# Fused SSM and mixture-of-experts kernel: two of four B products of each unit of the last batch move to TensorE

**Profile.** One profiled execution on the slowest core, in us unless ns is written; L12 is line 12 of the kernel. 1 busy time (PEld: TensorE's weight loads), 2 busy tenths in 40 slices (PEclk: granted clock), 3 DMA queues, 4 the chain that ended last, 5 costly groups with the idle time before them and its releaser, 6 DMA issues. The chain is left out here.

```text
span 533.2 us, 7038 instructions
## 1 busy us (share of the span) xinstructions
PE 441.3 (83%) x2192; PEld 322.3 (60%) x2192; DVE 495.0 (93%) x474; ACT 372.6 (70%) x806; POOL 423.3 (79%) x221
## 2 busy tenths in 40 slices
PE   6989998789889999988994868988778645776896
PEld 5858666556656667655653655866657534765664
DVE  3779879999989999899999999999999999999994
ACT  1463756767987856576898966769988756885550
POOL 1025648999966658899977999997889999999992
PEclk9985999999999999999997999999998886868998
DMA  8628502565427990437006710002003512000003
GB/s 275 257 86 323 206 0 100 210 236 167 168 101 297 309 361 31 139 138 252 26 2 247 246 41 0 21 20 80 1 22 98 219 35 85 20 1 0 21 1 98
DMA packets 21332, 65.85 MB, mean 124 GB/s; under 512 B 2768, under 2 KB 3024, under 8 KB 19120
## 3 DMA queue, kind: packets, MB, share of 16 engines
q1 hardware_dynamic: 18192, 56.50, 30.3%
q0 software_dynamic: 2256, 8.13, 4.2%
q10 hardware_dynamic: 848, 0.79, 0.5%
HBM read 53.22 MB, written 12.19 MB: 123 GB/s over the span
## 5 line engine op out<-in xcount | busy, mean ns | idle before, releaser
L519 POOL TENSOR_TENSOR st<-st,cb 128x1024 f32<-128x1024 f32 x127 | 298.0, 2365 | 41.0 <-DVE st L830 31.9
L830 DVE TENSOR_TENSOR_SCAN st<-dA,st 128x1024 f32<-128x1024 f32 x128 | 290.2, 2277 | 4.3 <-ACT dA L620 4.0
L620 ACT ACTIVATE dA<-dl,ch 128x255 f32<-128x255 f32 x512 | 212.6, 465 | 64.5 <-DVE st L830 64.0
L1048 PE MATMUL yp<-cst,st 128*128 128x128 f32 x1024 | 137.6, 288 | 22.6 <-POOL st L519 22.6
L1048 PEld LDWEIGHTS yp<-cst,st 128*128 128x128 f32 x1024 | 123.5, 150 | 36.4 <-POOL st L519 29.5
L819 DVE TENSOR_TENSOR st<-wp,bb 128x1024 f32<-128x1024 f32 x104 | 124.8, 1200 | 2.5 <-DMA bb<-bc_by_state 1.2
L1045 PE MATMUL mp<-wg,xnt 128*128 128x512 f32 x128 | 60.1, 615 | 4.8 <-DVE ur L864 2.3
L1045 PE MATMUL mp<-shared,yd 128*128 128x256 f32 (+1 forms) x224 | 61.7, 429 | 1.1 <-DVE gt L1029 0.8
L1045 PE MATMUL mp<-shared,xgt 128*128 128x512 f32 x120 | 54.5, 597 | 2.8 <-DVE yr L1021 2.3
L510 POOL TENSOR_TENSOR st<-wsb,bb 128x1024 f32<-128x1024 f32 x24 | 56.8, 2367 | 0.0
L1045 PE MATMUL mp<-xnt,wu 128*128 128x256 f32 x224 | 50.5, 380 | 1.6 <-DVE fg L1029 1.6
(11 more groups left out here) (124 smaller groups left out, 400.6 us busy)
## 6 DMA issues: line engine op xcount, KB each, us to landing
shared<-in_exp_w SPq DMA_DIRECT2D x15, 1024.0 KB, 5.2
cb<-bc_by_state SPq DMA_DIRECT2D x16, 512.0 KB, 6.6
bb<-bc_by_state SPq DMA_DIRECT2D x15, 512.0 KB, 4.8
tokens_by_expert<-xr POOLq DMA_DIRECT2D x1, 3840.0 KB, 12.9
xg<-tokens_by_expert SPq DMA_DIRECT2D x15, 256.0 KB, 5.8
ebr<-in_exp_b SPq DMA_DIRECT2D x15, 256.0 KB, 6.0
expert_rows<-yr SPq DMA_DIRECT2D x15, 256.0 KB, 2.0
shared<-in_x SPq DMA_DIRECT2D x8, 256.0 KB, 8.4
```

Of the source, the lines that this page charges most:

```text
L519: nc.gpsimd.tensor_tensor(st[:, q % R_STATE, :], st[:, q % R_STATE, :], cb[:, c * CW:(c + 1) * CW], ALU.mult).then_inc(cm_done, 1)
L620: last = nc.scalar.activation(dA[q % 2][:, n * STEPS + 1:(n + 1) * STEPS], dl[:, i % R_DELTA, 1:STEPS], ACT.Exp, scale=ch[:, j, at:at + 1])
L830: nc.vector.tensor_tensor_scan(st[:, q % R_STATE, :], dA[q % 2][:, :], st[:, q % R_STATE, :], 0.0, ALU.mult, ALU.add).then_inc(scan_done, 1)
L1048: return nc.tensor.matmul(o, src, ident, is_transpose=True, start=start, stop=stop, skip_group_check=True)
```

**Timings so far.**

| what | value |
|---|---|
| median of 3 runs | 537.73 us |
| the profiled execution's own time | 534.96 us |
| its span | 533.2 us |
| mean granted clock of TensorE | 0.933 |
| DVE (VectorE) busy | 495.0 us (93%) |
| PE (TensorE matmul) busy | 441.3 us (83%) |
| POOL (GpSimd) busy | 423.3 us (79%) |
| ACT (ScalarE) busy | 372.6 us (70%) |

**Reference program.**

```python
ssm_p = u @ Wx.T
dt, Bm, Cm = split(ssm_p, [32, 48])         # each then RMS-normalised
delta = softplus(dt @ Wdt.T + dt_bias)
def step(state, xs):
    dA = exp(d_t[..., None] * A)
    state = dA * state + (d_t * u_t)[..., None] * B_t[:, None, :]
    y_t = einsum('bdn,bn->bd', state, C_t)
    return (state, y_t)
...
s = ((y + u * D_param) * silu(gate)) @ W_out.T
g = silu(expert_layer(xn))                  # each token by its best of 8 experts
x = x + s * g
```

**Change tried.** In batch 3, chunks 1 and 3 of each unit (16 chunks) are "crossed". Their product w\*B is made by TensorE: w of a pair of units is transposed (`WT`) and copied to SBUF (`WA`), and multiplied by diagonal matrices that hold B (`BT`, `BC`, `BD`: B transposed, copied, spread over the diagonal, once for the batch). The result goes into the PSUM buffer `dA[1]`, and the decay of these chunks into one SBUF buffer (`decay`, in the place of `ebr`). The scan then takes its decay from SBUF and its product from PSUM. No DMA loads B for these chunks. Numbers of the step table and the order `FIRST` move, most by 1 to 3 steps.

```diff
+CROSSED = {3: (1, 3)}
...
-B_LOAD_AT = ((26, 28, 29, 29), (29, 30, 27, 29), (30, 31, 27, 31))
+B_LOAD_AT = ((27, 28, 29, 29), (29, 31, 27, 29), (28, 31, 29, 31))
...
-    "OM": (64, 68, 76, 77, 87, 89, 100, 100, 109, 115, 121, 123),
-    "OA": (72, 80, 88, 102, 118, 125),
-    "OP": (117, 126),
+    "OM": (64, 68, 76, 77, 87, 89, 95, 99, 108, 115, 120, 122),
+    "OA": (73, 80, 89, 102, 119, 125),
+    "OP": (121, 126),
...
+    "BT": (90,),
+    "BC": (91,),
+    "BD": (95, 95),
+    "WT": (94, 102, 110, 118),
+    "WA": (95, 103, 111, 119),
...
 def pooled(q):
 
-    return q % CH == POOLED and q // CH in POOLED_UNITS
+    return q % CH == POOLED and not crossed(q) and q // CH in POOLED_UNITS
...
+        bt = sb("bt", [P, TB, STATES])
+        wt = (xgt[:, :, :].rearrange("p (u t) c -> p u t c", u=2), yr[:, :].rearrange("p (u t c) -> p u t c", u=2, t=TB))
+        decay = ebr[:, :, :].rearrange("p s h -> p (s h)")
...
+        def diagonal(c):
+
+            return bb[:, c * CW:(c + 1) * CW].rearrange("p (t n s) -> p t n s", t=TB, n=NC)
...
-                if q >= 2:
+                home = dA[q % 2]
+                if crossed(q):
+                    home = decay
+                    act.wait_ge(decay_cleared, 1)
+                    before = [k for k in range(q) if crossed(k)]
+                    if before:
+                        act.wait_ge(scan_done, before[-1] + 1)
+                elif q >= 2:
                     act.wait_ge(scan_done, q - 1)
...
+                for tt in range(TB):
+                    for n in range(NC):
+                        at = NC * c + n
+                        made = nc.scalar.activation(diagonal(c)[:, tt, n, :], ident, ACT.Copy, scale=bt[:, tt, at:at + 1])
+                made.then_inc(diag_done, 1)
...
+            def crossed_scan(q):
+
+                dve.wait_ge(exp_done, q + 1)
+                dve.wait_ge(px_done, on_tensor(q + 1))
+                dve.wait_ge(nsum_done, q - R_STATE + 1)
+                nc.vector.tensor_tensor_scan(st[:, q % R_STATE, :], decay, dA[q % 2][:, :], 0.0,
+                                             ALU.mult, ALU.add).then_inc(scan_done, 1)
...
-                    if q + 2 < CHUNKS and not pooled(q + 2):
+                    if q + 2 < CHUNKS and not pooled(q + 2) and not crossed(q + 2):
                         product(q + 2)
...
+            def products(q):
+
+                i, c = divmod(q, CH)
+                pe.wait_ge(diag_done, ordinal(("BD", i // JT, c)) + 1)
+                pe.wait_ge(freed["WT"], i // 2 - BP * min(CROSSED) + 1)
+                pe.wait_ge(scan_done, q - 1)
+                o = dA[q % 2][:, :].rearrange("p (n t) -> p n t", n=NC)
+                for n in range(0, NC, 2):
+                    for tt in range(TB):
+                        last = mm(o[:, n:n + 2, tt * P:(tt + 1) * P], wt[i // 2 % 2][:, i % 2, tt, :],
+                                  diagonal(c)[:, tt, n:n + 2, :], True, True)
+                last.then_inc(px_done, 1)
...
             for q, tasks in PLAN:
 
+                if q + 1 < CHUNKS and crossed(q + 1):
+                    products(q + 1)
 
                 sum_last = (q - SUM) % CH == 0
                 if not sum_last and 0 <= q - SUM < CHUNKS:
                     sum_states(q - SUM)
```

More of the change, by code:

```diff
@@ L128 @@
     "O": (62, 64, 74, 75, 85, 87, 94, 98, 107, 114, 119, 121),
[3 rows of a table removed]
[3 rows of a table added]
     "OR": (124,),
     "BL": (127, 130),
[2 rows of a table removed]
[2 rows of a table added]
     "OL": (133, 133),
[1 row of a table removed]
-}
-FIRST = ("UA", "OA", "G", "LG", "XM", "FG", "BE", "E", "CH", "DP", "DE", "XS", "X", "XR", "B", "OF", "D", "OL",
-         "XP", "OM", "XN", "UC", "XT", "BL", "OQ", "SU", "EV", "GA", "DX", "RO", "U", "RP", "DW", "T", "RT", "LN",
-         "SC", "O", "OP", "BA", "TA", "DM", "Y", "XA", "OR")
[6 rows of a table added]
+}
+FIRST = ("OA", "G", "LG", "XM", "LN", "FG", "E", "OM", "CH", "DP", "DE", "XS", "X", "XR", "B", "D", "OL", "XP",
+         "XN", "UC", "UA", "XT", "OQ", "BE", "SU", "T", "EV", "GA", "DX", "RO", "U", "RP", "DW", "O", "OP", "BA",
+         "TA", "SC", "DM", "RT", "BL", "Y", "XA", "OF", "OR", "BT", "BC", "BD", "WT", "WA")
 LAST = CHUNKS + SUM + 3
@@ L168, in tasks_of @@
         return [(kind,)]
+    if kind in ("BT", "BC"):
+        return [(kind, b) for b in CROSSED]
+    if kind == "BD":
+        return [(kind, b, c) for b in CROSSED for c in CROSSED[b]]
+    if kind in ("WT", "WA"):
+        return [(kind, BP * b + p) for b in CROSSED for p in range(BP)]
     if kind == "OQ":
@@ L204 @@
 ORDER = [t for _, ts in PLAN for t in ts]
-PE_KINDS = ("T", "U", "X", "XM", "D", "G", "RT", "XT", "E", "B", "O", "OP")
+PE_KINDS = ("T", "U", "X", "XM", "D", "G", "RT", "XT", "E", "B", "O", "BT", "WT", "OP")
 JOBS = [t for t in ORDER if t[0] in PE_KINDS]
@@ L217, with crossed, on_tensor @@
     BANK[_t], BEFORE_IN_BANK[_t], _had[_b] = _b, _had[_b], _t
+def crossed(q):
+    return q % CH in CROSSED.get(q // (CH * JT), ())
+def on_tensor(chunks):
+    return sum(map(crossed, range(chunks)))
 def pooled(q):
-    return q % CH == POOLED and q // CH in POOLED_UNITS
+    return q % CH == POOLED and not crossed(q) and q // CH in POOLED_UNITS
 def b_loads(b, c):
@@ L230, in on_vector @@
 def on_vector(chunks):
-    return chunks - on_gpsimd(chunks)
+    return chunks - on_gpsimd(chunks) - on_tensor(chunks)
 def on_gpsimd(chunks):
@@ L341, in ssm_moe_program @@
         freed = {n: sem(f"freed_{n}") for n in PE_KINDS[:-1] + ("LG", "BL")}
+        diag_done, px_done, decay_cleared, px_cleared = sem("diag_done"), sem("px_done"), sem("decay_cleared"), sem("px_cleared")
         cleared, zeroed, const_half = sem("cleared"), sem("zeroed"), sem("const_half")
@@ L406, in load_bc @@
                 if which == 0:
-                    if b:
+                    if c in CROSSED.get(b, ()):
+                        return
+                    if b and crossed(last):
+                        sp.wait_ge(px_done, on_tensor(last + 1))
+                    elif b:
                         sp.wait_ge(wb_done, on_vector(last + 1))
@@ L561, in _ @@
                             pool.wait_ge(pb_done, on_gpsimd(2 * CH * p))
+                        if (p - 1) // BP in CROSSED:
+                            pool.wait_ge(filled["WT"], p - BP * min(CROSSED))
                         nc.gpsimd.tensor_tensor(wsb[:, :], pair(dl, p, R_DELTA), pair(ur, p, R_U), ALU.mult).then_inc(w_done, 1)
@@ L615, in exps @@
                     act.wait_ge(delta_done, i // 2 + 1)
-                if q >= 2:
+                home = dA[q % 2]
[6 more added lines that the diff above has]
+                elif q >= 2:
                     act.wait_ge(scan_done, q - 1)
+                    if crossed(q - 2):
+                        act.wait_ge(px_cleared, on_tensor(q - 1))
                 for n in range(NC):
                     at = V_A + NC * c + n
-                    last = nc.scalar.activation(dA[q % 2][:, n * STEPS + 1:(n + 1) * STEPS], dl[:, i % R_DELTA, 1:STEPS],
+                    last = nc.scalar.activation(home[:, n * STEPS + 1:(n + 1) * STEPS], dl[:, i % R_DELTA, 1:STEPS],
                                                 ACT.Exp, scale=ch[:, j, at:at + 1])
@@ L657, in softplus_second_half, with diagonals @@
                 softplus_out(1, spx_done, spe_done, spl_done)
+            def diagonals(b, c):
+                last = CH * JT * b - CH + c
+                act.wait_ge(freed["BT"], list(CROSSED).index(b) + 1)
+                if crossed(last):
+                    act.wait_ge(px_done, on_tensor(last + 1))
+                elif c == POOLED:
+                    act.wait_ge(pb_done, on_gpsimd(last + 1))
+                    act.wait_ge(wb_done, on_vector(last + 1))
+                else:
+                    act.wait_ge(wb_done, on_vector(last + 1))
+                for tt in range(TB):
[3 more added lines that the diff above has]
+                made.then_inc(diag_done, 1)
             def table(name):
@@ L681, in _ @@
                         table("silu_and_others")
-                    job = {"TA": "T", "UA": "U", "XS": "X", "GA": "G", "XA": "XT", "BA": "B", "DX": "D"}.get(t[0])
+                    if t[0] == "BD":
+                        diagonals(t[1], t[2])
+                    job = {"BC": "BT", "WA": "WT", "TA": "T", "UA": "U", "XS": "X", "GA": "G", "XA": "XT", "BA": "B", "DX": "D"}.get(t[0])
                     if job:
@@ L705, in _ @@
                         last.then_inc(ua_done, 1)
+                    if t[0] == "BC":
+                        nc.scalar.activation(bt[:, :, :], m[:, 0:TB * SSM].rearrange("p (t s) -> p t s", t=TB)[:, :, RANK:RANK + STATES],
+                                             ACT.Copy).then_inc(freed["BT"], 1)
+                    if t[0] == "WA":
+                        if n < 2:
+                            act.wait_ge(freed["E"], ETILES)
+                            act.wait_ge(s_ys, 16 * ETILES)
+                        else:
```

(31 more changed lines are left out.)

**Outcome.** The kernel now needs 1.3% more time.

The changed kernel takes 543.48 us (median of 4 runs, 542.53 to 545.1) against 537.7 us. The ratio is 1.0126, with a 95% interval of 1.0101 to 1.0151: by the ratio 6.8 us slower, by the medians alone 5.8 us.

What follows compares the result with a forecast made beforehand. VectorE and GpSimd were taken to bound the last batch together (19.55 and 19.59 of 20 us busy). Products give at most 11.2 us, less 3.5 us for waits: gain 7.7 us, 530.0 us, 8 in 10 between 525.5 and 535.0 us.

Steps and rivals of the forecast that it cites:

- What VectorE and GpSimd lose: At the crossed chunks of the last batch, VectorE loses 10 x 1.12 = 11.2 us of products, GpSimd 6 x 2.37 = 14.2 us.
- What a crossed chunk costs TensorE: Four matmuls of 256 columns per crossed chunk, 0.23 us each, about 0.9 us, up to twice that at a lower clock.
- One scan and one product, 3.3 us, until they are needed; that mostly fits: TensorE's products may start when the scan two before has ended, leaving 3.3 us until needed, which mostly fits.
- 8 us of 20 idle, taken for room: In a stretch of the last batch, TensorE was said to have 8 of 20 us to spare.
- The waits: 3.5 us taken off: Deduction of 3.5 us for late products, ScalarE's reduced slack, and VectorE and GpSimd being nearly tied.
- The other side: Products late at nearly every crossed chunk, TensorE's clock at 0.70: 16 waits of 1 us, about 542 us; slower given 0.11.
- ScalarE's sixteen diagonal blocks ahead of the first crossed scan: ScalarE makes them at step 95, ahead of chunk 97's decay; one of the waits covered by the 3.5 us deduction.

**Why the prediction was wrong.**

The forecast was 530.0 us and a chance of 0.84 for faster; the kernel takes 543.5 us, 1.26% (1.01 to 1.51%) slower. The step that failed is the one that took TensorE's idle time for room: the products would mostly fit there, and 3.5 us off the gain would cover the waits. VectorE's waits grew by 18.1 us instead, 15.0 us among the scans of the last batch and 3.1 us behind them, against 11.2 us of products saved.

**The main cause.** The change gives TensorE, which does its matmuls in order, 16 x 1.75 = 28 us of products in a part of the kernel where it only seemed to have room, and makes VectorE's scans wait for them. Two kernels show it. The same 28 us of TensorE work added to the kernel before, with nothing else changed and no scan waiting for it directly, makes that kernel 10.7 us slower (ratio 1.02, 1.0147 to 1.0252). And with half of the products left out, the changed kernel gets 4.2 us back (ratio 1.0047 against 1.0126). The two numbers price the load in two kernels and need not agree. A second, separate part is the order of the work: moving three tasks of the step table (a gate multiplication one step earlier, an output multiplication one step later, half an output projection four steps earlier) gives 4.9 us back (1.0035). With the three tasks moved and half of the products left out, the kernel is at 0.9959, faster than before, though it does not do all of the work. The new step table by itself, in the kernel before, costs 1.6 us (1.003).

By the traces, the 18.1 us of added waits are these: 7.8 us in two scans whose products stood behind other work of TensorE (3.68 and 4.12 us), 3.2 us for a silu placed behind the multiplication that needs it, 3.1 us behind the last scan, 2.65 us that begin with ScalarE's diagonal blocks at the start of the batch, and 1.3 us of small ones.

**What VectorE and GpSimd lose: right.** Ten products of 1.12 us were to leave VectorE, 11.2 us, and six leave GpSimd. They did (104 to 94 and 24 to 18 products over the kernel), and the scan that takes its decay from SBUF and its product from PSUM has the same 2.28 us.

**What a crossed chunk costs TensorE: wrong by two.** The step said four matmuls of 0.23 us, 0.9 us, from a row "x16" of 3.62 us. But that row is one output task of eight matmuls in the program: in this trace one float32 matmul is two rows, a transpose is one. The price was in the row, 3.62 / 8 = 0.45 us each. The products take 1.9 us, and delay what follows by 1.75 us. The Trainium skill ("FP8 and Floating Point Precision", section "TensorE Precision Notes") says that a true float32 matmul makes 4 passes through the array. An estimate from that page, at one column per cycle in each pass: 256 columns x 4 passes at 2.4 GHz are 0.43 us, 1.7 us for four matmuls, and the trace's 1.75 us agrees.

**"One scan and one product, 3.3 us, until they are needed; that mostly fits": wrong.** The time between two scans is VectorE's. TensorE comes to the products only when everything ahead of them in its queue is done, and each of those tasks has a wait of its own. Before the scan that waited 3.68 us, TensorE had first idled 4.18 us for a gate multiplication on VectorE, and then did 3.27 us of sums, a projection of 1.38 us and only then the products, 1.99 us; VectorE had nothing to do for the last 3.68 us of it. Before the scan that waited 4.12 us, TensorE had 7.05 us of output matmuls ahead of the products. The Trainium skill ("PSUM — Partial Sum Buffer", section "Engine vs sequencer instructions") says that matmuls start and complete in program order; the timelines here agree.

**8 us of 20 idle, taken for room: the step that failed.** Between 440 and 460 us of the kernel before, TensorE's timeline has these two idle times:

```profile
444.43 0.66 PE L1048 MATMUL yp<-cst,ud 128*128 128x128 f32 x2 [8.45 <-DVE ygt L1016]
...
455.25 0.61 PE L1048 MATMUL yp<-cst,ud 128*128 128x128 f32 x2 [3.78 <-DVE ygt L1016]
```

The part of them inside the stretch is 4.4 + 3.8 = 8.2 us, all of the 8 us that seemed free, and both end with a gate multiplication on VectorE (L1016). VectorE in turn waits for the sums to free its buffers: in the kernel with the added load TensorE idles 6.98 us for that multiplication, and then a product on VectorE waits 3.05 us for TensorE's sums. Such idle time is a link of a loop. The 28 us of added load made VectorE wait 9.0 us among its scans in place of 1.3 (eight waits of its timeline), and 4.28 us in place of 0.94 behind the last one.

**The waits: 3.5 us taken off, 18.1 us found.** Among the scans of the last batch VectorE waited 16.3 us in place of 1.3, and behind the last scan 4.05 us in place of 0.94. The wait at the end is the order and not only the load: the products of the last chunk must wait for the scan two before, and an output task of 5.31 us stands behind them and ahead of the last sums. In the kernel before, that task starts 6.8 us before the last scan ends. With the three tasks moved and half of the products left out TensorE even idled 0.92 us before those products, and VectorE still waited 3.19 us at the end. Some of the waits came from the moved steps, which the prediction did not price at all: an output multiplication placed a step ahead of its silu waited 3.9 us instead of 0.7.

**The other side: right in kind.** The prediction named late products behind sums and tasks, and 542 us, as the strongest way to a slower kernel, and gave it too small a chance. It spread them over all 16 chunks with a low clock. In fact four of the 16 scans waited, three of them long (2.65, 3.68 and 4.12 us, of which the first was ScalarE's), and the clock was not the reason: with more to do, TensorE was granted 0.91 to 1.00 of its full clock from 420 to 500 us, where it had 0.70 to 0.91 before. The prediction also named ScalarE's sixteen diagonal blocks ahead of the first crossed scan, and was right: they take 4.79 us, that scan waits 2.65 us, and with half of the products left out it still waits 2.64 us, for ScalarE's decay.

**Still open.** With half the crossing (one chunk of each unit) the kernel stays at 1.0127. Two more products and seven memsets on VectorE take about 3.6 us there, and VectorE's waits hardly fall (19.9 in place of 20.4 us, the last one included). The lower clock (0.85 in place of 1.00 in one stretch, products of 3.75 us) and the unchanged order were both seen in it, but not separated. No run took away ScalarE's diagonal blocks or moved the last output task by itself.

**What to carry to other kernels.**

Before work moves to an engine with idle time, look at what ends that idle time: if it is the engine that is to be relieved, it is a link of a loop and not room, and a kernel with the load alone added prices it in one run. Price a matmul by counting the program's matmuls behind a known row, since a row of the profile need not be one of them. When an engine that works in order gets a task with a deadline, the tasks and waits ahead of it in the queue count as much as its own length, and the step table has to be laid out anew around it. Look at the end above all: there, a task that waits for another engine holds back all the work behind it.

**What the runs showed of the hardware.**

- A float32 matmul of 256 columns is two rows in the trace and costs 0.43 to 0.45 us at the full clock; a float32 transpose of 128 x 128 is one row and costs 0.11 to 0.12 us (16 in 1.91 us, and 16 more in 1.75 us).
- TensorE does the same products in 1.9 us at 2.4 GHz, and in 3.65 and 3.75 us (granted clock 0.53 and 0.50) after it had idled 2.22 and 3.38 us for a scan. Between 440 and 460 us, with the products added, its granted clock was 0.91 in place of 0.70.
- ScalarE's exponential took 497 ns into SBUF and 464 ns into PSUM for 128 x 255 elements, and its copy with a scale of a 128 x 128 block 0.30 us (16 in 4.79 us).
